# Attention's output projection in rounded high and low parts for heads 0 to 2, with one raw weight buffer in place of two

## The chip, the cores and the metric

The kernel runs on one NeuronCore of one Trainium2 chip. The metric is the device time of one execution in microseconds (us), lower is better; the time of a kernel is the median of its runs. The engines are TensorE (PE in the profile, its weight loads PEld), VectorE (DVE), ScalarE (ACT), GpSimd (POOL) and the DMA queues, which SyncE (SP) and ScalarE issue to.

## The reference

One block of a small model on x of 128 rows by 512, in float32:

```python
x = x + attention(layernorm(x), ctx, Wq, Wk, Wv, Wo)   # 16 query heads of 96, 4 key/value heads, 2048 + 128 keys
x = x + mamba(layernorm(x), W_in, conv_w, Wx, Wdt, A, D, W_out)
x = x + ffn(layernorm(x), gate, up, down)              # int weights, zero points and scales by groups of 128
```

Attention has four key/value heads ("heads" from here on), each shared by four query heads (G = 4). For each of them `out = softmax(q k^T / sqrt(96)) v`, and the sixteen outputs of 96 columns are multiplied by the output matrix Wo (512 x 1536).

## The kernel before, in words

The kernel is written with a stream of instructions for each engine and counting semaphores between them; an engine's stream runs strictly in the order written. Matrix products of attention are made in three passes: an operand is rounded to the type fp32r (the high part, written by ScalarE), the rest is the low part (VectorE subtracts), and `mm3` adds high by high, high by low and low by high. A plain fp32 matmul is one call in the code and shows as two MATMUL records in the profile.

After the key and value projections comes the loop that this case is about: 72 steps `s`, of which 68 (`NT`) are four heads of 17 key tiles (`KT`), and `LAG = 4` more drain it. With `h, t = s // 17, s % 17`, a step holds:

- TensorE: scores of tile s (mm3, three matmuls with 512 columns), then what `step_extra[s]` lists, then the value product of tile s - 4 (three matmuls more, summed in one bank per head). Scores of s need the low part of s - 3 (three score banks).
- `step_extra`: "mx" (maxima of the next head's scores, nine in each of the first three heads), "nm", "sm" (softmax sums of the head before, at t = 5), and "pr", the projection of the head before, in two halves at t = 8 and t = 11, each with two products of 96 rows by 512 columns into two banks, which VectorE scales and adds to `x_res`.
- ScalarE: the exponential twice (once rounded, to PH, L565, once exact, in place, L566). At t = 3 of the next head it waits for `head_done` and copies the head's output from its bank to `o_raw` (L572). The first value product of the next head (at t = 4) waits for that copy, as it overwrites the bank.
- VectorE: the extras' maxima or sums, then the low part PL (L845).

After the loop the last head is projected (`sm`, `pr` 3,0 and 3,1), the rows are normalised, and the mamba part follows.

SyncE issues nearly all loads in one written order. Around the loop it is: eight weight units for the feed-forward part (rows of zero points and scales, each load into a slot that GpSimd must have used up before, as GpSimd dequantises the weights in the background), then the output matrix of heads 0 and 1 into `WO[0]` and `WO[1]`, then for each h = 0 to 3:

```python
sp_q.wait_ge(q["head_done"], h + 1)
... # w_gate, three units, w_up, w_dn
while unit < by_pool and owner[unit] == h:
    load_unit()                      # waits until GpSimd has used up the slot
if h + 2 < KV:
    sp_q.wait_ge(*projected(h))
    load(WO[h % 2][:], A["wo"][:, (h + 2) * G:(h + 3) * G, :], f"wo_in{h % 2}")
```

There are eight units for each of h = 0, 1 and 2 and none for h = 3. ScalarE issues `w_inu` (2 MB) after the copy of head 2's output, and `w_ing` (two times 1 MB), `w_x` and `w_dt` after that of head 3.

Of the kernel before, what the change touches and what calls it, by code (L numbers as in the profile page):

```python
# [5 lines left out]
F32 = mybir.dt.float32  # L6
F32R = mybir.dt.float32r
I32 = mybir.dt.int32
ALU = mybir.AluOpType
ACT = mybir.ActivationFunctionType  # L10
# [42 lines left out]
def build(nc, A, out):  # L53
    with ExitStack() as ctx:
# [17 lines left out]
        class Row:  # L72
# [53 lines left out]
        att.at += 3 * G * T * 4  # L126
        PH = [att.put(f"PH{i}", [P, G * T], F32R) for i in range(NP)]
        PL = [att.put(f"PL{i}", [P, G * T], F32R) for i in range(NP)]
        WO = [att.put(f"WO{i}", [HD, G, D]) for i in range(2)]
        rows_at = att.at  # L130
        w_gate3 = att.put("w_gate3", [P, I])
        w_up3 = att.put("w_up3", [P, I])
        o_raw_at = att.at
        o_raw = att.put("o_raw", [HK, G * T])


        ZB = D * 4
# [49 lines left out]
        scores = [banks[0], banks[1], banks[3]]  # L187

        names = (
            "x_in wk_in wv_in wo_in0 wo_in1 wout_in winu_in wing_in wing_late wx_in par_in ctx_in0 ctx_in1 wq_in0 wq_in1 "  # L190
            "zs_in0 zs_in1 zs_in2 zs_in3 zs_in4 zs_in5 zs_in6 zs_in7 zs_in8 zs_in9 zs_in10 zs_in11 zs_in12 zs_in13 wgate_in wup_in wdn_in out_done "
            "consts pads stat_ok rstd_ok xn_ok wk_split wv_split ctx_split wraw_free wq_free raw_free "
            "kv_filled kv_high kv_free aux_filled0 aux_filled1 aux_free0 aux_free1 q_high xT_copy wk_high "
# [58 lines left out]
        def projected(h):  # L252

            pair, k = aux_of(("pr", h, 1))
            return aux_filled[pair], k + 1
# [79 lines left out]
        def _(sp_q):  # L335
            def load(dst, src, s):
                sp_q.dma_start(dst, src).then_inc(q[s], 16)
# [45 lines left out]
            load(w_up3[:].bitcast(I32), A["up_w"][:, KD - 1, :], "wup_in")  # L383
            while unit < FIRST:
                load_unit()
            load(WO[0][:], A["wo"][:, 0:G, :], "wo_in0")
            load(WO[1][:], A["wo"][:, G:2 * G, :], "wo_in1")

            for h in range(KV):
                sp_q.wait_ge(q["head_done"], h + 1)  # L390
                if h < KD - 1:
                    load(w_gate[:, h, :].bitcast(I32), A["gate_w"][:, h, :], "wgate_in")
                    for _ in range(3):
                        load_unit()
                    load(w_up[:, h, :].bitcast(I32), A["up_w"][:, h, :], "wup_in")
                if h == KV - 1:
                    sp_q.wait_ge(q["wing_in"], 16)
                    sp_q.wait_ge(q["wing_late"], 16)
                    sp_q.wait_ge(q["wx_in"], 48)
                    for m in range(2):  # L400
                        load(w_out[m][:], A["w_out"][:, 3 * m:3 * m + 3, :], "wout_in")
                lo, hi = down_tiles(h)
                load(w_dn[:, lo:min(hi, IT - 1), :].bitcast(I32), A["down_w"][:, lo:min(hi, IT - 1), :], "wdn_in")
                if hi == IT:
                    load(w_dnx[:].bitcast(I32), A["down_w"][:, IT - 1:IT, :], "wdn_in")
                while unit < by_pool and owner[unit] == h:
                    load_unit()
                if h + 2 < KV:
                    sp_q.wait_ge(*projected(h))
                    load(WO[h % 2][:], A["wo"][:, (h + 2) * G:(h + 3) * G, :], f"wo_in{h % 2}")  # L410
            sp_q.wait_ge(*projected(KV - 1))
            load(w_out[2][:], A["w_out"][:, 6:DT, :], "wout_in")
            load_unit()
# [76 lines left out]
        def _(act):  # L490
# [66 lines left out]
            for s in range(NT + LAG):  # L557
                h, t = s // KT, s % KT
                if s < NT:
                    act.wait_ge(q["s_filled"], s + 1)  # L560
                    if s == 0:
                        act.wait_ge(q["kv_filled"], kv_items_upto(NCH - 1))
                    if s >= NP:
                        act.wait_ge(q["pv_ok"], s - LAG)
                    act.activation(PH[s % NP][:], scores[s % 3][:, :], ACT.Exp, scale=SCALE)  # L565
                    act.activation(scores[s % 3][:, :], scores[s % 3][:, :], ACT.Exp, scale=SCALE).then_inc(q["exp_ok"], 1)  # L566
                if s >= LAG and (s - LAG) % KT == KT - 1:
                    hd = (s - LAG) // KT
                    act.wait_ge(q["head_done"], hd + 1)
                    if hd >= 1:  # L570
                        act.wait_ge(*projected(hd - 1))
                    act.activation(o_raw[:], banks[2][0:HK, :], ACT.Copy).then_inc(q["o_raw_ok"], 1)  # L572
                    if hd == KV - 2:
                        act.dma_start(w_inu[:], A["w_in"][:, :, 0:DI]).then_inc(q["winu_in"], 16)
                    elif hd == KV - 1:
                        act.wait_ge(*scaled(max(u for u in range(len(units)) if slots[u] == 0)))
                        for dst, src, done in ((w_ing[0][:], A["w_in"][:, :, DI:DI * 3 // 2], "wing_in"),
                                               (w_x[:], A["w_x"], "wx_in"),
                                               (w_dt[0:R, :], A["w_dt"], "wx_in"), (w_dt[R:R + 1, :], A["dt_bias"], "wx_in"),
                                               (w_ing[1][:], A["w_in"][:, :, DI * 3 // 2:2 * DI], "wing_late")):  # L580
                            act.dma_start(dst, src).then_inc(q[done], 16)
                for item in step_extra[s]:
                    if item[0] == "nm":
                        evac_aux(item)
# [115 lines left out]
        def _(dve):  # L700
# [135 lines left out]
            for s in range(NT + LAG):  # L836
                h, t = s // KT, s % KT
                for item in step_extra[s]:
                    if item[0] in ("mx", "sm", "pr"):
                        take_aux(item)  # L840
                if s < NT:
                    dve.wait_ge(q["exp_ok"], s + 1)
                    if s >= NP:
                        dve.wait_ge(q["pv_ok"], s - LAG)
                    dve.tensor_tensor(PL[s % NP][:], scores[s % 3][:, :], PH[s % NP][:].bitcast(F32),  # L845
                                      ALU.subtract).then_inc(q["pl_ok"], 1)
            take_aux(("sm", KV - 1))
            take_aux(("pr", KV - 1, 0))
            take_aux(("pr", KV - 1, 1))
# [134 lines left out]
        def _(pe):  # L984
# [11 lines left out]
            def start_aux(item):  # L996
# [36 lines left out]
                elif item[0] == "sm":  # L1033
                    h = item[1]
                    pe.wait_ge(q["o_raw_ok"], h + 1)
                    for g in range(G):
                        last = pe.transpose(a[:, g:g + 1], o_raw[HD:HK, g * T:(g + 1) * T], one[HD:HK, :])
                elif item[0] == "pr":
                    _, h, half = item
                    if half == 0:  # L1040
                        pe.wait_ge(q[f"wo_in{h % 2}"], 16 * (h // 2 + 1))
                    for m, bk in enumerate((a, b)):
                        g = 2 * half + m
                        last = pe.matmul(bk[:, :], o_raw[0:HD, g * T:(g + 1) * T], WO[h % 2][:, g, :],  # L1044
                                         start=True, stop=True)
                        if h == KV - 1 and m == 0:
                            last.then_inc(q["tail_ok"], 1)
                last.then_inc(aux_filled[pair], 1)
# [340 lines left out]
```

## Time and profile before

| | |
|---|---|
| time, median of 3 runs | 370.17 us (369.14 to 370.29) |
| the profiled execution | 371.35 us |
| its span | 369.6 us |
| mean granted clock of TensorE | 0.975 |
| TensorE busy | 339.3 us (92%) |
| VectorE busy | 250.8 us (68%) |
| ScalarE busy | 185.6 us (50%) |
| GpSimd busy | 178.6 us (48%) |
| output matrix loads | 4 of 768 KB |

The span is the time from the first to the last recorded instruction of the profiled execution, and that execution took 1.75 us more than its span. Busy shares are means over stages with different limits; they don't say which engine sets the end in one stage.

### The profile page before, as it was taken

How to read it: one execution, taken by the hardware profiler on the slowest of the kernel's cores; microseconds unless marked ns; L12 is line 12 of the kernel's file. 1: busy time of each engine (PE TensorE's matmuls, PEld its weight loads, DVE VectorE, ACT ScalarE, POOL GpSimd, SP SyncE). 2: the span in 40 equal slices, each digit the busy share in tenths (PEclk: the TensorE clock that was granted, in tenths of full speed). 3: DMA queues.
4: the chain of work that ended last, by engine and by line, in shares of the span. 5: the costliest groups of instructions: out<-in, count | busy, mean ns of one | idle time of the engine just before them, and what ended most of it. 6: DMA issues, size and time to landing. Idle time of an engine off the chain costs nothing.

```text
span 369.6 us, 5618 instructions
## 1 busy us (share of the span) xinstructions
PE 339.3 (92%) x2053; PEld 288.0 (78%) x2053; DVE 250.8 (68%) x401; ACT 185.6 (50%) x445; POOL 178.6 (48%) x139
## 2 busy tenths in 40 slices
PE   3999899999999999999999999879877687999996
PEld 2899899999878777777776766879876575879962
DVE  2836554756779687867874554563889999758940
ACT  4245433335366764576567564555599767121000
POOL 1565657579026751995887188420044577200000
PEclk9999999999999999999999999996968999999999
DMA  7544301200086479988864986884007000075000
GB/s 270 172 155 142 128 17 59 70 2 2 0 272 128 126 170 317 275 168 251 355 190 128 333 335 170 273 319 165 2 0 228 2 2 0 2 233 222 2 0 28
DMA packets 25725, 52.79 MB, mean 143 GB/s; under 512 B 3009, under 2 KB 17473, under 8 KB 25186
## 3 DMA queue, kind: packets, MB, share of 16 engines
q1 hardware_dynamic: 23920, 47.84, 42.0%
q10 hardware_dynamic: 1778, 4.59, 3.7%
q8 instruction: 16, 0.26, 0.3%
q14 instruction: 11, 0.09, 0.1%
HBM read 52.16 MB, written 0.26 MB: 142 GB/s over the span
## 4 chain that ended last, share of the span: by engine, by line
PE 76%; DVE 13%; issue 4%; ACT 3%; POOL 2%; POOLq 1%; DMA 1%; DVEq 0%; ACTq 0%
PE bank L987 15%; PE bank L989 14%; PE bank L988 14%; PE bank L1269 7%; DVE dBu L919 5%; PE bank L1023 4%; PE bank L1044 3%; PE bank L1252 3%; PE bank L1012 2%; PE bank L1193 2%; DVE dBu L925 2%; PE bank L1239 2%; PE bank L1160 2%; PE bank L1073 1%; DVE u_c L865 1%
## 5 line engine op out<-in xcount | busy, mean ns | idle before, releaser
L845 DVE TENSOR_TENSOR PL<-bank,PH 128x512 fp32r<-128x512 f32 x68 | 46.5, 688 | 24.1 <-ACT bank L566 20.3
L565 ACT ACTIVATE PH<-bank 128x512 fp32r<-128x512 f32 x68 | 40.7, 599 | 42.6 <-PE bank L989 42.5
L480 POOL TENSOR_TENSOR dBu<-B_b,du 128x2048 f32<-128x2048 f32 x6 | 27.2, 4537 | 43.4 <-DVE dBu L925 43.4
L776 DVE TENSOR_REDUCE part_max<-bank 128x2 f32<-128x512 f32 (+1 forms) x72 | 44.1, 656 | 3.5 <-PE bank L1023 3.3
L1239 PE MATMUL bank<-dBu,ident 128*128 128x128 f32 x256 | 35.0, 301 | 6.8 <-DVE dBu L925 6.6
L566 ACT ACTIVATE bank<-bank 128x512 f32<-128x512 f32 x68 | 40.3, 593 | 0.0
L1239 PEld LDWEIGHTS bank<-dBu,ident 128*128 128x128 f32 x256 | 33.4, 213 | 8.3 <-DVE dBu L925 7.9
L659 ACT ACTIVATE bank<-delta,a_par 128x127 f32<-128x127 f32 x112 | 33.1, 351 | 8.2 <-DVE dBu L919 8.2
L448 POOL TENSOR_SCALAR HH<-c_raw 128x1024 fp32r<-128x1024 f32 x7 | 19.4, 2772 | 25.2 <-PE bank L989 21.7
L919 DVE TENSOR_TENSOR_SCAN dBu<-bank,dBu 128x1024 f32<-128x1024 f32 x14 | 31.3, 2272 | 0.0
L987 PE MATMUL bank<-PH,VH 128*97 128x512 f32 x68 | 29.7, 437 | 0.0
L987 PE MATMUL bank<-QH,KH 97*128 97x512 f32 x68 | 27.5, 404 | 1.2 <-DVE PL L845 0.4
L987 PE MATMUL bank<-HH,WKH 128*128 128x256 f32 x96 | 27.8, 289 | 0.6 <-PE bank L1012 0.3
L822 DVE TENSOR_TENSOR KL<-bank,KH 32x256 fp32r<-32x256 f32 (+4 forms) x45 | 20.7, 460 | 11.0 <-ACT KH L547 10.0
L988 PE MATMUL bank<-HL,WKH 128*128 128x256 f32 x96 | 27.1, 283 | 0.0
L989 PE MATMUL bank<-HH,WKL 128*128 128x256 f32 x96 | 27.1, 283 | 0.0
L989 PE MATMUL bank<-QH,KL 97*128 97x512 f32 x68 | 26.8, 394 | 0.0
L988 PE MATMUL bank<-QL,KH 97*128 97x512 f32 x68 | 26.8, 394 | 0.0
L988 PE MATMUL bank<-PL,VH 128*97 128x512 f32 x68 | 26.7, 393 | 0.0
L989 PE MATMUL bank<-PH,VL 128*97 128x512 f32 x68 | 26.7, 393 | 0.0
L547 ACT ACTIVATE KH<-bank 32x256 fp32r<-32x256 f32 (+4 forms) x45 | 18.4, 408 | 16.2 <-PE bank L989 13.4
L450 POOL TENSOR_TENSOR HL<-c_raw,HH 128x1024 fp32r<-128x1024 f32 x8 | 19.1, 2390 | 9.2 <-ACT HH L538 8.6
(168 smaller groups left out, 793.3 us busy)
## 6 DMA issues: line engine op xcount, KB each, us to landing
c_raw<-in_ctx SPq DMA_DIRECT2D x8, 512.0 KB, 5.1
w_gate<-in_gate_w SPq DMA_DIRECT2D x4, 896.0 KB, 4.7
w_up<-in_up_w SPq DMA_DIRECT2D x4, 896.0 KB, 10.0
w_raw<-in_wq SPq DMA_DIRECT2D x4, 768.0 KB, 5.4
WO<-in_wo SPq DMA_DIRECT2D x4, 768.0 KB, 8.1
w_dn<-in_down_w SPq DMA_DIRECT2D x3, 768.0 KB, 11.9
w_inu<-in_w_in ACTq DMA_DIRECT2D x1, 2048.0 KB, 13.7
w_ing<-in_w_in ACTq DMA_DIRECT2D x2, 1024.0 KB, 10.7
```

Source lines behind the costliest of these rows:

```text
L480: pool.tensor_tensor(dBu[i % 3][:], B_b[:], du[:, i:i + 1, :].to_broadcast([P, N, T]), ALU.mult).then_inc(q["dBu_pool"], 1)
L565: act.activation(PH[s % NP][:], scores[s % 3][:, :], ACT.Exp, scale=SCALE)
L566: act.activation(scores[s % 3][:, :], scores[s % 3][:, :], ACT.Exp, scale=SCALE).then_inc(q["exp_ok"], 1)
L659: last = act.activation(decay(i, part)[:, m % (N // 2), 1:T], delta[:, i, 1:T], ACT.Exp, scale=a_par[:, i, m:m + 1])
L776: last = dve.tensor_reduce(part_max[:, 2 * m:2 * m + 2, j], bk[:, 0:2 * w].rearrange("p (g t) -> p g t", g=2), AX_X, ALU.max)
L845: dve.tensor_tensor(PL[s % NP][:], scores[s % 3][:, :], PH[s % NP][:].bitcast(F32), ALU.subtract).then_inc(q["pl_ok"], 1)
L919: dve.tensor_tensor_scan(flat, decay(i, part).rearrange("p n t -> p (n t)"), flat, 0.0, ALU.mult, ALU.add).then_inc(q["scan_ok"], 1)
L987: pe.matmul(dst, wh, xh, start=start, stop=False)
L988: pe.matmul(dst, wh, xl, start=False, stop=False)
L989: return pe.matmul(dst, wl, xh, start=False, stop=stop)
L1239: last = pe.matmul(banks[6 + i % 2][:, 0:T], ident[:], dBu[i % 3][:, m, :], start=False, stop=(m == N - 1))
L1269: last = pe.matmul(banks[2 * (m % 2) + side][:, c * T:(c + 1) * T], w_row(kind, k4)[:, i * P:(i + 1) * P], x_T[:, k4, :], start=(k4 == 0), ...
```

## The change

For heads 0, 1 and 2 the projection is no longer a plain fp32 product but an `mm3` of rounded parts, as the other products of attention. The last head's stays as it was. There are now three tiles for the output matrix in the place of two, `WOH` (high), and one place shared by `WO` (raw) and `WOL` (low, written over the raw part). New are, in each of heads 1 to 3 of the loop (for the head before it):

- ScalarE, after the exponentials of t = 0, 1, 2, 3: a wait for the load of the output matrix, and the rounding of its quarter t into `WOH`; and at t = 3, ahead of that, the rounding of `o_raw` into `o_high`.
- VectorE, after the low part of t = 1, 2, 3, 4: the quarter's low part into `WOL`; at t = 5 the low part of `o_raw`, in its place.
- TensorE: six fp32r matmuls for each half of the projection in place of two fp32 matmuls, after waits for `wo_low` and `ol_ok`.
- SyncE: only head 0's output matrix is loaded ahead of the loop of h. That of head h + 1 is loaded at the end of pass h, after the projection of head h, which now holds for h = 2 as well.

```diff
-        WO = [att.put(f"WO{i}", [HD, G, D]) for i in range(2)]
+        WOH = att.put("WOH", [HD, G, D], F32R)
+        wo_at = att.at
+        WO = att.put("WO", [HD, G, D])
+        WOL = at(wo_at, "WOL", [HD, G, D], F32R)
...
+        o_low = at(o_raw_at, "o_low", [HD, G * T], F32R)
+        o_high = att.put("o_high", [HD, G * T], F32R)
...
-            load(WO[0][:], A["wo"][:, 0:G, :], "wo_in0")
-            load(WO[1][:], A["wo"][:, G:2 * G, :], "wo_in1")
+            load(WO[:], A["wo"][:, 0:G, :], "wo_in")
...
-                if h + 2 < KV:
+                if h + 1 < KV:
                     sp_q.wait_ge(*projected(h))
-                    load(WO[h % 2][:], A["wo"][:, (h + 2) * G:(h + 3) * G, :], f"wo_in{h % 2}")
+                    load(WO[:], A["wo"][:, (h + 1) * G:(h + 2) * G, :], "wo_in")
...
                     act.activation(o_raw[:], banks[2][0:HK, :], ACT.Copy).then_inc(q["o_raw_ok"], 1)
+                    if hd < KV - 1:
+                        act.wait_ge(q["o_raw_ok"], hd + 1)
+                        act.activation(o_high[:], o_raw[0:HD, :], ACT.Copy).then_inc(q["oh_ok"], 1)
...
+                if 1 <= h and s < NT and t < G:
+                    act.wait_ge(q["wo_in"], 16 * h)
+                    if h >= 2:
+                        act.wait_ge(*projected(h - 2))
+                    act.activation(WOH[:, t, :], WO[:, t, :], ACT.Copy).then_inc(q["wo_high"], 1)
...
+                if 1 <= h and s < NT and 1 <= t <= G:
+                    dve.wait_ge(q["wo_high"], G * (h - 1) + t)
+                    dve.tensor_tensor(WOL[:, t - 1, :], WO[:, t - 1, :], WOH[:, t - 1, :].bitcast(F32),
+                                      ALU.subtract).then_inc(q["wo_low"], 1)
+                if 1 <= h and s < NT and t == LAG + 1:
+                    dve.wait_ge(q["oh_ok"], h)
+                    dve.tensor_tensor(o_low[:], o_raw[0:HD, :], o_high[:].bitcast(F32), ALU.subtract).then_inc(q["ol_ok"], 1)
...
-                    if half == 0:
-                        pe.wait_ge(q[f"wo_in{h % 2}"], 16 * (h // 2 + 1))
+                    if half == 0 and h == KV - 1:
+                        pe.wait_ge(q["wo_in"], 16 * KV)
+                    elif half == 0:
+                        pe.wait_ge(q["wo_low"], G * (h + 1))
+                        pe.wait_ge(q["ol_ok"], h + 1)
                     for m, bk in enumerate((a, b)):
                         g = 2 * half + m
-                        last = pe.matmul(bk[:, :], o_raw[0:HD, g * T:(g + 1) * T], WO[h % 2][:, g, :],
-                                         start=True, stop=True)
+                        c = slice(g * T, (g + 1) * T)
+                        if h < KV - 1:
+                            last = mm3(bk[:, :], o_high[:, c], o_low[:, c], WOH[:, g, :], WOL[:, g, :], True, True)
+                            continue
+                        last = pe.matmul(bk[:, :], o_raw[0:HD, c], WO[:, g, :], start=True, stop=True)
```

## Rows read from the trace of the kernel before

**Rows 1.** The page's busy times: microseconds (share of the span) and instructions of each engine
```profile
PE 339.3 (92%) x2053; PEld 288.0 (78%) x2053; DVE 250.8 (68%) x401; ACT 185.6 (50%) x445; POOL 178.6 (48%) x139
```

**Rows 2.** The page's chain that ended last, by engine
```profile
PE 76%; DVE 13%; issue 4%; ACT 3%; POOL 2%; POOLq 1%; DMA 1%; DVEq 0%; ACTq 0%
```

**Rows 3.** The chain in order of time, 130 to 155: start, length, what
```profile
144.47 0.23 PE bank L989
144.71 1.72 PE bank L1044 x4
```

**Rows 4.** Timeline at the start of head 1, ScalarE and TensorE: start, length, what
```profile
130.42 0.59 ACT L566 ACTIVATE bank<-bank 128x512 f32<-128x512 f32 x1
...
131.73 0.60 ACT L565 ACTIVATE PH<-bank 128x512 fp32r<-128x512 f32 x1 [0.72 <-PE bank L989]
...
132.22 0.59 ACT L566 ACTIVATE bank<-bank 128x512 f32<-128x512 f32 x1
...
136.24 0.60 ACT L572 ACTIVATE o_raw<-bank 97x512 f32<-97x512 f32 x1 [0.18 <-PEq L1125]
...
137.51 0.39 PE L987 MATMUL bank<-PH,VH 128*97 128x512 f32 x1
```

**Rows 5.** SyncE's queue in order of time, 120 to 240: issues
```profile
131.45 1.37 SPq L337 DMA_DIRECT2D WO<-in_wo  x2
...
163.91 0.43 SPq L337 DMA_DIRECT2D WO<-in_wo  x1
...
189.85 0.43 SPq L337 DMA_DIRECT2D WO<-in_wo  x1
...
229.01 1.97 SPq L337 DMA_DIRECT2D rows_c<-in_up_s  x1
```

**Rows 6.** Tile WO, issue to landing, windows 130:150, 160:180 and 186:200
```profile
DMA to landing us min/median/max: 8.7/9.8/10.9
...
DMA to landing us min/median/max: 7.1/7.1/7.1
...
DMA to landing us min/median/max: 7.5/7.5/7.5
```

**Rows 7.** Groups: ScalarE from SBUF to SBUF, by form, and VectorE's PL
```profile
L601 ACT ACTIVATE g_s<-g_s 128x512 f32<-128x512 f32 x2 | 1.3, 630 | 0.1
...
L845 DVE TENSOR_TENSOR PL<-bank,PH 128x512 fp32r<-128x512 f32 x68 | 46.5, 688 | 24.1 <-ACT bank L566 20.3
```

**Rows 8.** Timeline at the starts of heads 2 and 3, ScalarE and TensorE
```profile
162.98 0.59 ACT L566 ACTIVATE bank<-bank 128x512 f32<-128x512 f32 x1
...
170.07 0.40 PE L987 MATMUL bank<-PH,VH 128*97 128x512 f32 x1
...
195.55 0.59 ACT L566 ACTIVATE bank<-bank 128x512 f32<-128x512 f32 x1
...
196.45 0.60 ACT L565 ACTIVATE PH<-bank 128x512 fp32r<-128x512 f32 x1 [0.30 <-PE bank L989]
...
200.98 0.44 PE L987 MATMUL bank<-PH,VH 128*97 128x512 f32 x1
```

**Rows 9.** Timeline of TensorE behind the loop: the last head's projection
```profile
226.63 3.70 PE L1044 MATMUL bank<-WO,o_raw 96*128 96x512 f32 x8
```

**Rows 10.** Transfers issued from 224 to 250, and tile w_ing: us to landing
```profile
rows_c<-in_up_s SPq DMA_DIRECT2D x1, 224.0 KB, 10.1
...
DMA to landing us min/median/max: 8.8/10.7/12.5
```

**Rows 11.** Windows: busy by engine (instructions), granted clock, DMA share, GB/s
```profile
268.00:270.00 2.00, 0.59 (x2) 0.48 (x2) 1.13 (x3) 1.97 (x7) 0.00 (x0) 0.86 0.00 0
270.00:271.00 1.00, 0.24 (x2) 0.09 (x1) 1.00 (x2) 1.00 (x4) 0.00 (x0) 0.50 0.00 0
...
276.00:277.00 1.00, 1.00 (x9) 1.00 (x9) 0.97 (x3) 0.97 (x3) 0.61 (x1) 0.87 0.00 0
```

**Rows 12.** Transfers of the whole execution: the key weights' load
```profile
w_raw<-in_wk SPq DMA_DIRECT2D x1, 768.0 KB, 4.6
```

More of the change, by code:

```diff
@@ L189, in build @@
         names = (
-            "x_in wk_in wv_in wo_in0 wo_in1 wout_in winu_in wing_in wing_late wx_in par_in ctx_in0 ctx_in1 wq_in0 wq_in1 "
+            "x_in wk_in wv_in wo_in wo_high wo_low oh_ok ol_ok wout_in winu_in wing_in wing_late wx_in par_in ctx_in0 ctx_in1 wq_in0 wq_in1 "
             "zs_in0 zs_in1 zs_in2 zs_in3 zs_in4 zs_in5 zs_in6 zs_in7 zs_in8 zs_in9 zs_in10 zs_in11 zs_in12 zs_in13 wgate_in wup_in wdn_in out_done "
```

## The prediction

> **What bounds the kernel now.** I read the page's busy times first: TensorE is busy for 92% of the span, ScalarE for 50% [rows 1]. A busy share names no bound, so next the chain that ended last: 76% of it is TensorE, 3% ScalarE, 1% DMA [rows 2]. In order of time, the attention loop (from 102 to 225 us) is an unbroken run of matmuls; ScalarE idles behind them. So passes taken from TensorE there count one for one, and other engines have slack of some length. The question of this case is whether the work and above all the waits put into ScalarE's stream fit that slack. For that I read three timelines at the same places: ScalarE and TensorE at the starts of heads 1, 2 and 3 [rows 4, 8], and SyncE's issues [rows 5], with the time that a load of the output matrix takes [rows 6].
>
> **TensorE's gain.** A half of a projection holds the chain for 1.72 us, and an fp32r matmul of 512 columns for 0.23 [rows 3]. Six of those are 1.40 us, so a half gains 0.32, and the six halves of heads 0 to 2 gain 1.9 us. The Trainium skill ("FP8 and Floating Point Precision", section TensorE Precision Notes) says that true fp32 takes four passes; three in place of four would give a quarter of 1.72, 0.43 us for a half and 2.6 in all. The trace has the pass itself, and the sum goes by it.
>
> **The work on ScalarE and VectorE.** ScalarE gets 4 roundings of 512 columns and one of `o_raw` for a head; from SBUF to SBUF 512 columns take 0.63, and instructions follow each other a little sooner than their durations (the exponentials start 0.49 apart, each 0.6 long), so I count 0.6 for one and 1.1 for a pair of exponentials [rows 4, 7]. VectorE gets 5 subtractions of about 0.69, the time of PL, and has 24 us of idle before its 68 PL, most of it for ScalarE [rows 7]. Where ScalarE is in time both are hidden: the low part of step s is wanted by the scores of s + 3, over 4 us later. What is not slack is `o_raw`: the value product at t = 4 waits for it, and it ended at 136.84, 0.67 before that product started at 137.51 [rows 4]. ScalarE must therefore get through three roundings, three pairs and the copy, 3 x 0.6 + 3 x 1.1 + 0.6 = 5.7 us, plus some 0.1 of semaphores, from the moment that it may start on quarter 0 to the moment of that product. I call this 5.8 below.
>
> **Head 1: the load comes too late.** ScalarE is through the exponentials of step 17 at 131.0 [rows 4], and now waits there for head 0's output matrix. That load is issued at 131.45 [rows 5], because SyncE issues it behind units that wait for GpSimd. Before, it wasn't wanted until 144.7. Nothing lets it be earlier. Single loads of it took 7.1 and 7.5 us, two together 8.7 and 10.9 [rows 6]; now only one is issued here, so 7.3: it lands at 138.75. ScalarE stands until then; behind it stand exponentials 18 to 20 and the copy, TensorE has no low part 18 for the scores of 21, nor the freed bank. The value product starts at 138.75 + 5.8 = 144.5 in place of 137.5: **+7.0** (8.4 if the load takes 8.7). TensorE then has its work in line, and low parts and maxima come in time again.
>
> TensorE stands idle for most of 136.2 to 144.5. In the trace, after 266.7 to 270 with little work its granted clock fell from 2.4 to 1.2 GHz and came back at 276, five microseconds after dense work began [rows 11]. A fall in this gap would end near or a little past the restart. I take 1.3 us (0 to 3): **+1.3**.
>
> **Head 2: nothing.** SyncE's pass 0 starts at the end of head 0, ahead of the stall, and its pace is GpSimd's, so its load stays at 163.91 or comes sooner and lands by 171.0 [rows 5, 6]. ScalarE gets there at 163.57 [rows 8] + 8.3 - 0.64 = 171.2. Where maxima stand beside the scores it has pauses of some 0.7 between the exponentials [rows 4], 0.3 where not, which take the three roundings, and `o_raw` ends before its product. 0 (0 to 1).
>
> **Head 3.** Pass 1 of SyncE starts at the end of head 1, so it shifts with TensorE. Its load lands, in the times of before, at 189.85 + 7.5 = 197.35 [rows 5, 6]; ScalarE is there at 196.14 - 0.64 = 195.5. The value product can start at 197.35 + 5.8 = 203.15; it would have been at 200.98 - 0.64 = 200.34 [rows 8]. That is +2.8, less a little as pass 0's load no longer lies in front of pass 1: **+2.5**. Without any wait for the load it is still 195.5 + 5.8 - 200.34 = 1.0, as this head has no maxima and ScalarE's pauses are only 0.3 [rows 8]. Bounds 1 to 4.
>
> **The last head's load, the largest term.** Head 3's matrix was loaded at 189.85. Now it is issued at the end of pass 2, behind all eight units of h = 2. The last of them, with an issue of 1.97, ends at 231.0 in the trace [rows 5]. ScalarE's 2.5 us of delay also put off `w_inu`, which shares the DMA engines with the rows that GpSimd waits for, so GpSimd may start some 2 us sooner: between 227.2 and 231, I take 229. At that time ScalarE's queue issues 2.4 MB, and the small transfer issued at 229.01 took 10.1 us, the two of `w_ing` 8.8 and 12.5 [rows 10]. The bounds are 7.1 (alone) and 12.5; I take 10, as its nearest neighbour: landing at 239 (234.3 to 243.5). The projection, now in TensorE's stream itself waiting, was at 226.63 [rows 9], and would come at 226.63 + 2.5 - 0.64 = 228.5. So TensorE stands for **+10.5** (5.8 to 15). Late behind it are the sum into `x_res`, the norm and all of the mamba part, which has no slack against it: the chain runs through it.
>
> After ten idle microseconds the clock will be at its low level. The projection's four products, 3.44 us of matmuls, then take up to 6.9, less if the clock comes back within: **+2.5** (0 to 3.4). Later matmuls follow `hold_clock` and a norm as before.
>
> The Trainium skill ("DMA: Bandwidth & Descriptors", section Issuing engines are not separate DMA queues) has SyncE's and ScalarE's transfers on the same 16 engines; the 10.1 us of a 224 KB transfer beside `w_ing` agree.
>
> **Sum.** 7.0 + 1.3 + 0 + 2.5 + 10.5 + 2.5 - 1.9 = 21.9 us. On the profiled execution of 371.35 (span 369.6 and 1.75 around it) that is 393.2, on the median of 370.17 it is **392.0 us**. The likeliest case's own range is 384 to 401, from the bounds above, not all at one end.
>
> **The rivals.**
> - *Loads are quick.* A load of the same 768 KB took 4.6 us [rows 12]. Then head 1's lands at 136.05 and costs 136.05 + 5.8 - 137.5 = 4.3, too short for the clock; head 3's is in time (1.0); the last lands at 233.6, after the projection is wanted at 227.0: 6.6, and 1.0 for the clock: 4.3 + 1.0 + 6.6 + 1.0 - 1.9 = 11.0, 381.2 us. Against it: the output matrix has never landed in under 7.1 in this loop [rows 6], and the last meets more traffic. Chance 0.12. The Trainium skill ("DMA: Bandwidth & Descriptors", section Anatomy of one DMA) gives about 2 us plus the bytes at 436 GB/s, 3.8 us as an estimate, which is this case and a little less; the trace doesn't agree in this stage, with 7.1 to 10.9.
> - *The tail's load is in time.* If GpSimd's units of h = 2 were some 9 us sooner, the largest terms would go: 370.2 + 7.0 + 1.3 + 2.5 - 1.9 = 379.1 us. For it: GpSimd idles there for a transfer. Against: that idle is for rows behind `w_gate` and `w_inu`, moved by 2 us at most. Chance 0.05.
> - *Still slower.* Every load at its longest: head 1 8.4, clock 3, head 3 4, tail 15 and 3.4: 31.9 more, 402.1 us or above. Chance 0.08.
> - *Faster, the other side.* Only the passes reach the end: 370.2 - 1.9 = 368.3 us. It decides only if head 0's matrix were landed when ScalarE gets to it at 131.0, and the last one at 227; the first is issued after that moment. Chance 0.02. That the waits happen to cancel the gain, or the change does nothing, 369.1 to 371.3: 0.01.
>
> The forecast has the rest, 0.72. The range of 8 in 10 is 381 to 401: it takes in the quick loads' edge and leaves the tail rival and most of the top out. 0.3% (1.1 us) is about what a measurement of this kernel can tell from no change. Faster 0.02, same 0.01, slower 0.97.
>
> **What would show it.** In the changed kernel's timeline: ScalarE idle from 131.0 to about 138.8 with its rounding `WOH` released by the DMA of `WO`; TensorE's first value product of head 1 near 144.5; a low granted clock for some microseconds about there; head 2's `WOH` with no wait over 1 us; head 3's with a wait of 1 to 2; a `WO` issue as the last of SyncE's pass 2, and the last projection released by its DMA some ten microseconds after `hold_clock`. Six halves of the projection at 1.40 in the chain. The prediction is wrong if the load lands by 136, if ScalarE's catching up is much shorter than 5.8 us (the copy of `o_raw` is what to look at), or if the last `WO` is issued before 220 in the times of before.

## The result and the profile after

The changed kernel takes **392.97 us** (median of four runs, 391.82 to 395.55), the kernel before 370.02 beside it (369.14 to 370.29): a ratio of 1.063 (95% interval 1.058 to 1.069), slower by 23 us. The forecast was 392.0. Now and then an execution takes over 1.5% longer than the fastest of its kernel; the ratios here leave these out, the medians hold all.

The page of the changed kernel, first the busy times, then the granted clock in 40 slices, then the chain by engine:

```profile
PE 344.7 (88%) x2065; PEld 293.4 (75%) x2065; DVE 261.2 (67%) x416; ACT 192.9 (49%) x460; POOL 181.1 (46%) x139
...
PEclk9999999999899968999998899599887999999999
...
PE 58%; DMA 14%; DVE 11%; POOL 7%; issue 4%; ACT 4%; SPq 1%; POOLq 1%; DVEq 0%; PEldq 0%; ACTq 0%
```

Against [rows 1, 2]: TensorE has fewer passes to make, yet its busy time rose by 5.4 us, since some of the work ran at the low clock (the digits 6 and 5 in the middle). Its part of the chain fell from 76% to 58%, and the part of DMA has come from 1% to 14%. The same chain in order of time, with the pieces that are not matmuls of the loop (start, length, what):

```profile
129.79 7.80 DMA WO<-in_wo
...
207.74 0.43 SPq L342
208.22 5.83 DMA rows_b<-in_gate_s
...
217.90 12.42 DMA rows_b<-in_gate_s
...
237.32 8.74 DMA WO<-in_wo
246.19 6.93 PE bank L1070 x8
```

The output matrix stands in it twice, ahead of head 1's value product and ahead of the last projection. What is between the two matters too: the chain goes to the second load over GpSimd and the rows it waits for (12.42 us for a transfer of 224 KB), not over TensorE. The last load is issued at the end of pass 2, and the pace of that pass is GpSimd's.

ScalarE at the starts of heads 1 and 3 (start, length, line, operation, the idle time before it and what ended it), against [rows 4, 8]:

```profile
129.53 0.59 ACT L570 ACTIVATE bank<-bank 128x512 f32<-128x512 f32 x1
137.61 0.63 ACT L593 ACTIVATE WOH<-WO 96x512 fp32r<-96x512 f32 x1 [7.48 <-DMA WO<-in_wo]
...
142.15 0.59 ACT L576 ACTIVATE o_raw<-bank 97x512 f32<-97x512 f32 x1
...
206.66 0.63 ACT L593 ACTIVATE WOH<-WO 96x512 fp32r<-96x512 f32 x1 [3.17 <-DMA WO<-in_wo]
```

TensorE at the same places and at the last projection:

```profile
139.98 0.73 PE L1006 MATMUL bank<-QH,KH 97*128 97x512 f32 x1 [4.76 <-DVE PL L857]
142.88 0.71 PE L1006 MATMUL bank<-PH,VH 128*97 128x512 f32 x1 [0.46 <-ACT o_raw L576]
...
211.94 0.71 PE L1006 MATMUL bank<-PH,VH 128*97 128x512 f32 x1 [1.93 <-ACT o_raw L576]
...
238.67 0.91 PE L1013 MATMUL bank<-ident 128*128 128x128 f32 x6
246.19 6.91 PE L1070 MATMUL bank<-WO,o_raw 96*128 96x512 f32 x8 [6.28 <-DMA WO<-in_wo]
```

ScalarE's wait has become TensorE's: 4.76 for a low part that could not be made, then 0.46 for the copy of `o_raw`. The last projection waits 6.28 us for its matrix and takes 6.91 in place of 3.70 [rows 9], at the low clock. The window rows of the changed kernel (busy time of each engine and number of instructions, granted clock, DMA share, GB/s) show how long the clock stays down:

```profile
139.00:140.00 1.00, 0.02 (x1) 0.02 (x1) 0.77 (x2) 1.00 (x3) 0.00 (x0) 1.00 0.95 330
140.00:141.00 1.00, 1.00 (x3) 0.82 (x4) 0.78 (x2) 1.00 (x3) 0.00 (x0) 0.54 0.85 154
...
149.00:150.00 1.00, 1.00 (x6) 0.98 (x5) 0.31 (x2) 0.92 (x2) 1.00 (x1) 0.50 0.53 199
150.00:151.00 1.00, 1.00 (x5) 0.71 (x4) 1.00 (x2) 0.17 (x1) 0.86 (x3) 0.84 1.06 256
...
212.00:214.00 2.00, 2.00 (x5) 1.51 (x6) 0.59 (x1) 1.87 (x4) 0.00 (x0) 0.50 0.72 150
...
218.00:219.00 1.00, 1.00 (x5) 0.73 (x4) 0.04 (x1) 0.86 (x2) 1.00 (x1) 0.71 0.80 320
...
244.00:246.00 2.00, 0.00 (x0) 0.00 (x0) 0.00 (x0) 0.55 (x2) 1.15 (x2) 0.50 1.01 291
```

After the stop in head 1 TensorE is busy from 140 on, but for the 0.46 us, at 1.2 GHz (0.50) until 150.3. The same comes after the shorter stop in head 3, from 211.9 until about 218.6.

Where the 21.3 us between the profiled executions (spans 369.6 and 390.9) came from is read at marks that both traces have: the copy of the next head's maxima at the start of heads 1 to 3, the first matmul of `hold_clock` behind the loop, the last projection, and the first transposes of the norm behind it.

| start of | before | after | the stretch ahead grew by |
|---|---|---|---|
| head 1 | 127.90 | 127.02 | -0.9 |
| head 2 | 160.47 | 168.48 | +8.9 |
| head 3 | 193.06 | 200.37 | -0.7 |
| `hold_clock` | 225.46 | 238.67 | +5.9 |
| last projection | 226.63 | 246.19 | +6.35 |
| transposes | 233.38 | 256.16 | +3.2 |
| end | 369.6 | 390.9 | -1.5 |

### The profile page after: what moved, and what is told of

Read it like the earlier page. It is cut to its first block, busy times and chain, and to the rows that moved or that the text cites. A ratio compares the mean times of both kernels' runs of the same rounds, so it can differ in the third digit from the quotient of the medians.

```text
span 390.9 us, 5680 instructions
## 1 busy us (share of the span) xinstructions
PE 344.7 (88%) x2065; PEld 293.4 (75%) x2065; DVE 261.2 (67%) x416; ACT 192.9 (49%) x460; POOL 181.1 (46%) x139
## 3 DMA queue, kind: packets, MB, share of 16 engines
q1 hardware_dynamic: 23920, 47.84, 38.3%
## 4 chain that ended last, share of the span: by engine, by line
PE 58%; DMA 14%; DVE 11%; POOL 7%; issue 4%; ACT 4%; SPq 1%; POOLq 1%; DVEq 0%; PEldq 0%; ACTq 0%
PE bank L1006 11%; PE bank L1008 10%; PE bank L1007 10%; DMA rows_b<-in_gate_s 8%; PE bank L1294 6%; DVE dBu L938 5%; DMA WO<-in_wo 4%; PE bank L1277 3%; PE bank L1042 3%; PE bank L1031 2%; DVE dBu L944 2%; PE bank L1218 2%; PE bank L1070 2%; POOL w_gate L475 1%; PE bank L1264 1%
## 5 line engine op out<-in xcount | busy, mean ns | idle before, releaser
L1264 PE MATMUL bank<-dBu,ident 128*128 128x128 f32 x256 | 33.3, 291 | 6.7 <-DVE dBu L944 6.6
L1264 PEld LDWEIGHTS bank<-dBu,ident 128*128 128x128 f32 x256 | 31.6, 204 | 8.3 <-DVE dBu L944 7.8
L1006 PE MATMUL bank<-QH,KH 97*128 97x512 f32 x68 | 28.9, 426 | 7.0 <-DVE PL L857 6.5
L1006 PE MATMUL bank<-PH,VH 128*97 128x512 f32 x68 | 28.9, 424 | 2.4 <-ACT o_raw L576 2.4
L1008 PE MATMUL bank<-QH,KL 97*128 97x512 f32 x68 | 28.5, 418 | 0.0
L1007 PE MATMUL bank<-QL,KH 97*128 97x512 f32 x68 | 28.4, 418 | 0.0
L1007 PE MATMUL bank<-PL,VH 128*97 128x512 f32 x68 | 27.9, 410 | 0.0
L1008 PE MATMUL bank<-PH,VL 128*97 128x512 f32 x68 | 27.7, 407 | 0.0
L551 ACT ACTIVATE KH<-bank 32x256 fp32r<-32x256 f32 (+4 forms) x45 | 18.3, 408 | 15.1 <-PE bank L1008 13.4
L1042 PEld LDWEIGHTS bank<-KH,QH 96*128 96x128 f32 x144 | 23.1, 201 | 2.6
```

Source lines behind the costliest of these rows:

```text
L1006: pe.matmul(dst, wh, xh, start=start, stop=False)
L1007: pe.matmul(dst, wh, xl, start=False, stop=False)
L1008: return pe.matmul(dst, wl, xh, start=False, stop=stop)
L1042: last = pe.matmul(bk[:, (g % 2) * w:(g % 2 + 1) * w], QH[0:HD, h, g * T:(g + 1) * T], KH[0:HD, h, lo:hi], start=True, stop=True)
L1264: last = pe.matmul(banks[6 + i % 2][:, 0:T], ident[:], dBu[i % 3][:, m, :], start=False, stop=(m == N - 1))
```

## The experiments

The theory: three waits for the one buffer (head 1, head 3, tail) and the low clock behind each make the loss; the arithmetic itself gives back what the passes promise. The rivals are that the added work of ScalarE and VectorE costs on its own, and that the stalls do not add up. All kernels were timed beside the kernel before (medians 370.73 us for the first four, 370.54 for the next four, 370.61 for the last three). Ratios are to it, with their 95% intervals. Edits are against the changed kernel, except where another is named, and ... marks what is cut from them.

### e1: the passes alone

The kernel before, with both `WO` buffers and their loads and none of the work of ScalarE and VectorE; the projections of heads 0 to 2 are `mm3` of tiles that are there already, in the same shape (so the real projection of these heads is left out). The edit is against the kernel before.

```diff
+                        if h < KV - 1:
+                            kc = slice(g * P, (g + 1) * P)
+                            last = mm3(bk[:, :], KH[0:HD, h + 1, kc], KL[0:HD, h + 1, kc], QH[0:HD, h + 1, :],
+                                       QL[0:HD, h + 1, :], True, True)
+                            continue
```

> The kernel before, with only TensorE's part of the change: the projection halves of heads 0 to 2 are three fp32r passes each product, fed from tiles that lie ready (keys and queries of the running head) in place of the attention output and the output matrix, so the projection itself is left out for these heads. No rounding, no new wait, the loads as before. Theory (the passes are the gain, the waits the loss): 368.1 us, 1.9 less, with 1.40 for a half in the chain. A quarter of each half, as four passes to three would give: 367.4. If the loop's end were set by ScalarE or VectorE: 370.0.

Measured: 368.71 us, 0.9954 (0.9935 to 0.9973). By the ratio the passes are worth 1.7 us (1.0 to 2.4 by its interval), 0.28 for a half. The term of -1.9 stands.

### e2: one raw buffer alone

The kernel before, with the one buffer and the loads of the change, the old fp32 projection and none of the roundings; `WO_gap` only keeps the addresses behind it. The edit is against the kernel before.

```diff
-        WO = [att.put(f"WO{i}", [HD, G, D]) for i in range(2)]
+        WO = att.put("WO", [HD, G, D])
+        att.put("WO_gap", [HD, G, D])
...
-            load(WO[0][:], A["wo"][:, 0:G, :], "wo_in0")
-            load(WO[1][:], A["wo"][:, G:2 * G, :], "wo_in1")
+            load(WO[:], A["wo"][:, 0:G, :], "wo_in0")
...
-                if h + 2 < KV:
+                if h + 1 < KV:
                     sp_q.wait_ge(*projected(h))
-                    load(WO[h % 2][:], A["wo"][:, (h + 2) * G:(h + 3) * G, :], f"wo_in{h % 2}")
+                    load(WO[:], A["wo"][:, (h + 1) * G:(h + 2) * G, :], "wo_in0")
...
-                        pe.wait_ge(q[f"wo_in{h % 2}"], 16 * (h // 2 + 1))
+                        pe.wait_ge(q["wo_in0"], 16 * (h + 1))
```

> The kernel before, with only the loads' part of the change: one raw buffer, the four loads where the changed kernel has them, plain fp32 products, no rounding. Theory (the last load behind the units of pass 2 is late by itself): the first three are wanted at t = 8 and hidden, the last lands some 12 us after the projection wants it and costs 3 more for the clock: 385 us. Rival (the rounding work makes the loss): 370.

Measured: 389.92 us, 1.0533 (1.0501 to 1.0565). The loop is as before: `hold_clock` starts at 225.30, before at 225.46. All the loss is behind it:

```profile
243.67 6.14 PE L1044 MATMUL bank<-WO,o_raw 96*128 96x512 f32 x8 [17.13 <-DMA WO<-in_wo]
```

Its last load, issued at 230.87, took 12.7 us. ScalarE had issued the 2 MB of `w_ing` from 225.4 on, and this transfer stood behind them; the window 224 to 250 of its DMA view:

```profile
w_ing<-in_w_in ACTq DMA_DIRECT2D x2, 1024.0 KB, 12.7
...
WO<-in_wo SPq DMA_DIRECT2D x1, 768.0 KB, 12.7
```

In the changed kernel the loop is late, `w_ing` with it, and the last `WO` goes ahead of it, issued at 237.32 and 8.7 us to landing. ScalarE's first issue of `w_ing` there:

```profile
238.66 0.56 ACTq L588 DMA_DIRECT2D w_ing<-in_w_in  x1
```

So the tail alone costs 19 us, and the whole change only 3 more by the medians, 4 by the ratios. The earlier stalls are partly time that the tail would have waited anyway. My 385 had the tail too cheap.

### e3: head 0's matrix loaded early

```diff
-            while unit < FIRST:
+            while unit < 4:
                 load_unit()
             load(WO[:], A["wo"][:, 0:G, :], "wo_in")
+            while unit < FIRST:
+                load_unit()
```

> The changed kernel, with head 0's output matrix loaded four units sooner, the other loads as they are. Theory: head 1's stall goes (9.6 us with its clock), but then ScalarE gets to head 2's rounding at about 163 in the times of before, where the load of pass 0, whose pace is GpSimd's, lands at 168 to 171: a new stall of 5 to 8 there, with the clock 7.5 to 9. Sum 390 to 392. Rival (each stall stands by itself): 393.0 - 9.6 = 383.4. Rival (ScalarE's work in head 1 is the loss, not the wait): 393.

Measured: 395.45 us (391.1 to 397.0), 1.0645 (1.0592 to 1.0698), no gain at all where 1 to 3 us were expected (390 to 392). Head 1's stall is gone (`o_raw` is copied by 136.89, before by 136.84), but the wait turns up in head 2 and in the tail. Who waited for `WO` in this kernel (us in all, times):

```profile
  PE bank L1072: 15.1, 1
  ACT WOH L595: 5.9, 1
```

The last load was issued at 234.80 and took 13.0. What the removal of one stall of a shared buffer saved was lost again at the next two.

### e4: the clock held through the tail's wait

```diff
             start_aux(("sm", KV - 1))
+            hold_clock(25)
             start_aux(("pr", KV - 1, 0))
```

> The changed kernel, with 25 more idle matmuls (50 records, 6 us) between the last head's softmax sums and its projection, while TensorE waits for the load. Theory (the low clock behind the wait costs 3.2): 389.8 us, the last projection at 3.7 in place of 6.9. Rival (the clock is no part of it, the slow products are from memory traffic): 393, with the products at 6.9.

Measured: 392.83 us (390.03 to 394.66), 1.0606 (1.0561 to 1.0652): beside 392.97 there is no difference to be told. The row does show the clock's part:

```profile
249.34 3.60 PE L1070 MATMUL bank<-WO,o_raw 96*128 96x512 f32 x8
```

The projection takes 3.60 in place of 6.91, so 3.3 us of the loss are the low clock. But the dummy matmuls ran until 249.3, while the matrix (issued at 239.10, 7.9 us) had landed by 247.0: 2.2 of the 3.3 were given back, and 0.9 more went because the matrix landed that much later than in the changed kernel (246.06). In this execution heads 1 and 3 took 1.8 and 2.0 us longer. The mechanism is shown by the row, not by the time.

### e5: the last matrix loaded early

The load of pass 2 behind its fourth unit of eight, not behind the last.

```diff
+                early = (13, 22, 28)[h] if h == 2 else 0
                 while unit < by_pool and owner[unit] == h:
                     load_unit()
-                if h + 1 < KV:
+                    if unit == early:
+                        sp_q.wait_ge(*projected(h))
+                        load(WO[:], A["wo"][:, (h + 1) * G:(h + 2) * G, :], "wo_in")
+                if h + 1 < KV and not early:
```

> The changed kernel, with the last head's output matrix loaded in pass 2 behind its fourth unit in place of the eighth, all else as it is. Theory (the late last load): the wait of 6.3 and the 3.2 of slow products behind it go, the stalls of heads 1 and 3 stay: 383 to 385 us. Rival (the end is set by something else that comes late with it, as the ScalarE loads or GpSimd): 390 or more.

Measured: 387.48 us, 1.0455 (1.0422 to 1.0489). The tail's wait is gone:

```profile
243.07 0.41 PE L1060 MATMUL bank<-one,o_raw 1*128 1x1 f32 x4
243.40 3.70 PE L1074 MATMUL bank<-WO,o_raw 96*128 96x512 f32 x8
```

But only 5.5 us came back of the 9.5 that wait and clock had, less than the theory and more than the rival had it. Heads 1 and 3 were longer here (44.1 and 39.0 us from mark to mark, 41.5 and 38.3 in the changed kernel; head 1's load took 8.5), and now everything lost in the heads reaches the end. Another 1.7 us went behind the transposes, where the profiled executions differ that much among themselves.

### e6: all four matrices loaded early

The moves of e3 and e5 together, and the same for passes 0 and 1 (`if h in [0, 1, 2]`, ahead of the last 3, 2 and 4 units): loads issued at 115.2, 153.8, 187.2 and 215.9.

> The changed kernel, with all four loads of the output matrix issued sooner (behind 4 units; then in each pass behind the projection that frees the buffer, ahead of the last 3, 2 and 4 units). All rounding and subtracting stays. Theory (the waits are the loss, the added work costs 1.0 at the start of head 3 alone): 370.2 - 1.9 + 1.0 = 369.3 us, 368.5 to 371. Rival (ScalarE's and VectorE's added work is a good part of the loss): 375 or more.

Measured: 370.60 us, 0.9999 (0.9978 to 1.0019). No instruction waits for `WO`; the first rounding of head 1 and the last projection, without a wait, and the loads' times:

```profile
131.03 0.61 ACT L599 ACTIVATE WOH<-WO 96x512 fp32r<-96x512 f32 x1
...
227.63 3.70 PE L1076 MATMUL bank<-WO,o_raw 96*128 96x512 f32 x8
...
DMA to landing us min/median/max: 5.3/7.6/10.5
```

The arithmetic is that of the changed kernel, with the same one raw buffer, so **the 23 us are all of them the place of the loads**. By the medians 1.9 us over e1 are left, by the ratios 1.7, about as much as the passes gain. From mark to mark head 1 takes 32.9 and head 2 33.5 us, in e1 31.9 and 31.9. TensorE's waits for VectorE's maxima in the loop, which e1 does not have (us in all, times, longest):

```profile
PE bank L1048 <- DVE part_max L794: 0.7, 2, 0.4
PE bank L1012 <- DVE part_max L794: 0.7, 2, 0.5
```

With 0.4 for `o_raw` these are 1.8 us, so most of the rest looks like the price of the added work on VectorE and ScalarE. But e6 differs from e1 in the place of the loads too, and no run has that alone.

### e7: the roundings late

Quarters rounded at t = 4 to 7, behind the copy of `o_raw`; each half of the projection waits for its own two low parts.

```diff
-                if 1 <= h and s < NT and t < G:
+                if 1 <= h and s < NT and 4 <= t < 4 + G:
...
-                    act.activation(WOH[:, t, :], WO[:, t, :], ACT.Copy).then_inc(q["wo_high"], 1)
+                    act.activation(WOH[:, t - 4, :], WO[:, t - 4, :], ACT.Copy).then_inc(q["wo_high"], 1)
...
-                        pe.wait_ge(q["wo_low"], G * (h + 1))
+                        pe.wait_ge(q["wo_low"], G * h + 2 * half + 2)
```

> The changed kernel, with its loads where they are, but the rounding of the output matrix four steps later (ScalarE at t = 4 to 7, VectorE at t = 5 to 8, each projection half waiting for its two quarters only). Theory: heads 1 to 3 have their load in time within 1 us, only the last load is late, as it was alone with one raw buffer (389.9), less the passes of two heads: 388.5 us. If the stalls of heads 1 and 3 and that of the tail simply added up: 393.0 - 9.6 - 6.5 = 377.

Measured: 391.06 us (388.65 to 395.04), 1.0528 (1.048 to 1.0577). The stalls in the heads are gone (1.7 us of waiting for `WO` in all, though heads 1 and 2 take 35.3 and 34.0 us), `hold_clock` starts at 228.47, 10 us sooner than in the changed kernel, and the end is the same:

```profile
244.24 6.67 PE L1070 MATMUL bank<-WO,o_raw 96*128 96x512 f32 x8 [14.53 <-DMA WO<-in_wo]
```

The last load was issued at 231.13 and took 13.0. With e2 and e3 this is the third kernel in which the tail takes what the heads give.

### e8: the roundings late and the last matrix early

The edits of e7 and e5.

> Both: the rounding four steps later and the last load behind the fourth unit of pass 2. Theory: no stall is left and the passes' gain comes through: 370.2 - 1.9 = 368.3 us, 367.5 to 370. Rival (VectorE, with its subtractions now beside projection and maxima, comes late for the scores): 371 to 374.

Measured: 375.46 us, 1.0139 (1.0109 to 1.0169), above the rival's range too. Both waits for `WO` are gone (0.3 us is left), and yet it is 4.9 us over e6. In part this is because the roundings now meet the maxima and the projection on VectorE. VectorE around the first half of the projection, then TensorE:

```profile
143.09 1.25 DVE L865 TENSOR_TENSOR WOL<-WO,WOH 96x512 fp32r<-96x512 f32 x1
144.26 1.27 DVE L792 TENSOR_REDUCE part_max<-bank 128x2 f32<-128x512 f32 x2
145.46 0.67 DVE L861 TENSOR_TENSOR PL<-bank,PH 128x512 fp32r<-128x512 f32 x1
146.05 1.59 DVE L865 TENSOR_TENSOR WOL<-WO,WOH 96x512 fp32r<-96x512 f32 x1
```

```profile
144.43 0.47 PE L1010 MATMUL bank<-WOH,o_high 96*128 96x512 f32 x1 [0.66 <-issue]
...
152.21 0.50 PE L1010 MATMUL bank<-WOH,o_high 96*128 96x512 f32 x1 [0.89 <-DVE part_max L792]
```

From 139.5 to 152 VectorE has no pause over 0.21 us, and TensorE waits for it: at 152.21 by name, at 144.43 by the times, since `WOL` ends at 144.34 (the profile names no releaser there). So VectorE's slack here is small, and by e6 and e8 the change's own place of the roundings, ahead of this stretch, is the better one. By the marks the three heads account for 2.0 us of the difference; the rest is not explained.

### e9: only head 0's matrix late

e6 without the edit of e3, so the early place for all but the first load.

> As the run with all four loads early (370.6 us), but with the first load back where the changed kernel has it, behind eight units. Theory: head 1's stall and its low clock alone, 9.6 to 12 us by the distance between two of ScalarE's copies in three profiled executions: 380 to 383 us. Rival (the stall is absorbed later once the tail is free): 376 or less.

Measured: 380.40 us, 1.0287 (1.0234 to 1.0341). This is head 1's stall alone: 9.8 us over e6 by the medians, 10.7 by the ratios, as the theory had it.

```profile
138.41 0.63 ACT L597 ACTIVATE WOH<-WO 96x512 fp32r<-96x512 f32 x1 [8.28 <-DMA WO<-in_wo]
```

### e10: one raw buffer, the last matrix early

e2 with the move of e5.

```diff
                 while unit < by_pool and owner[unit] == h:
                     load_unit()
+                    if h == 2 and unit == 28:
+                        sp_q.wait_ge(*projected(h))
+                        load(WO[:], A["wo"][:, (h + 1) * G:(h + 2) * G, :], "wo_in0")
-                if h + 1 < KV:
+                if h + 1 < KV - 1:
```

> The run with one raw buffer, plain products and no rounding (389.9 us), with only the last load moved to behind the fourth unit of pass 2. Theory (one load's place is all of that loss): 370.5 us, 369.5 to 372. Rival (one buffer in place of two costs by itself): 375 or more.

Measured: 373.47 us, 1.0081 (1.0053 to 1.011). Of e2's 19.2 us, 16.3 went by moving one load. The 2.9 that are left were not expected: the theory had 0, and its rival 4.5 or more. Its profiled execution was the longest of nine (377.63); in it the load was issued at 215.71 and took 13.9 us, and TensorE waited 3.2 for it:

```profile
229.77 6.29 PE L1047 MATMUL bank<-WO,o_raw 96*128 96x512 f32 x8 [3.19 <-DMA WO<-in_wo]
```

Whether the median's executions had a part of this wait stays open. A load 11 us ahead of its use was not safe here.

### e11: the roundings spread, all matrices early

e6 with the quarters of heads 0 and 1 rounded at t = 4, 7, 10 and 12 and their projection halves at t = 13 and 14, those of head 2 at 4 to 7 with halves at 10 and 12, to keep the subtractions away from each other. The later projections also free the buffer later, so that the loads of passes 0 and 1 stand one and two units further back than in e6, and each half waits for its own two low parts.

```diff
+                early = (14, 24, 28)[h] if h < KV - 1 else 0
...
-            if h >= 1 and t in (LAG + 4, LAG + 7):
+            if h >= 1 and t in pr_at(h):
...
+def pr_at(h):
+    return (13, 14) if h < KV - 1 else (10, 12)
...
+def round_at(h):
+    return (4, 7, 10, 12) if h < KV - 1 else (4, 5, 6, 7)
```

> All loads early, and VectorE's new work put beside steps without maxima: in heads 1 and 2 the quarters are rounded at t = 4, 7, 10, 12 and their low parts made a step later, with the projection halves at t = 13 and 14; in head 3 rounded at 4 to 7, projected at 10 and 12. Theory (with the waits gone, what keeps the run with early loads 1.9 us over the passes alone is VectorE's place among the maxima): 368.5 us, 367.5 to 369.5. Rival (that work costs wherever it stands, as GpSimd holds up subtractions between SBUF tiles): 370 to 371.

Measured: 380.73 us median (375.44 to 382.92), 1.0182 (1.0135 to 1.023), a clear miss against both the theory and the rival. In its fastest execution, which is the profiled one, the first half of the projection waited 1.83 us, heads 1 and 2 took 34.0 and 34.5 us, and the last projection waited 0.6 for its load (issued at 219.2, 10.9 us). `WOL` took 0.68 us in the middle of twelve here, 1.06 in e6, so the subtractions themselves were shorter; what made the loss is open, as the halves and the loads were moved with them. No version that computes the whole block beat the kernel before; e6 is level with it.

| kernel | head 1 | head 2 | head 3 | wait of the last projection | median us |
|---|---|---|---|---|---|
| before | 32.6 | 32.6 | 32.4 | none | 370.0 |
| after | 41.5 | 31.9 | 38.3 | 6.3 | 393.0 |
| e1 | 31.9 | 31.9 | 31.8 | none | 368.7 |
| e2 | 32.6 | 32.6 | 32.4 | 17.1 | 389.9 |
| e3 | 32.1 | 39.5 | 32.1 | 15.1 | 395.5 |
| e5 | 44.1 | 31.9 | 39.0 | none | 387.5 |
| e6 | 32.9 | 33.5 | 32.1 | none | 370.6 |
| e7 | 35.3 | 34.0 | 32.2 | 14.5 | 391.1 |
| e8 | 34.2 | 34.1 | 32.2 | none | 375.5 |
| e9 | 42.0 | 32.0 | 32.2 | none | 380.4 |

Lengths are from mark to mark in the profiled execution, head 3's to `hold_clock`.

## Why the prediction came out, and which of its terms did not

The time (392.0 against 392.97) and the sign were right, and the likeliest case was the one that came. Several terms were not of the forecast size, and they offset each other, in part for a reason and in part by luck.

**Passes, -1.9.** Right: -1.7 in e1, and in the changed kernel six matmuls from 153.26 to 154.64, 1.38 us for a half that took 1.72 [rows 3]. The Trainium skill ("FP8 and Floating Point Precision", TensorE Precision Notes) has fp32 at four passes, which with every pass of equal length would have given 2.6; that is outside e1's interval of 1.0 to 2.4, if narrowly, and the row's own price was nearer.

**Head 1's stall, +7.0.** Right in place and size: the value product came 5.4 us later with the head starting 0.9 sooner, +6.3. The load took 7.8 us where 7.3 was counted, and ScalarE's catching up from the landing to the product 5.3 where 5.8 was. The profiled executions of e4, e5 and e9, which have the same head 1, give 8.3, 8.0 and 7.1 for this term, so it is 6.3 to 8.3.

**The clock behind it, +1.3.** Too small. The rest of head 1's 9.6 us (41.46 against e1's 31.86) is 3.3: 1.2 GHz lasted until 150.3, some ten us of full work, where [rows 11] had made me expect it to end about the restart. 3.3 is just over my bound of 3. The row used came from a different stretch, and in it the clock came back five us after the work did; at half the speed those alone are 2.5 us, so the 1.3 was low by its own row. In e4, e5 and e9 the rest of head 1 over e1 is 3.1, 4.2 and 3.1. e9 has the two terms together without the rest: 9.8 us, forecast 8.3.

**Head 2, nothing.** Right: 31.89 us, e1's 31.91.

**Head 3, +2.5, and no clock term.** The place was right (a wait of 3.17 of ScalarE's rounding for the load; the prediction had named 1 to 2). Against e1 the head cost 6.5 us, more than its upper bound of 4: some 3.6 is the later value product and 2.9 what came behind it, at the low clock from 211.9 to 218.6. That a TensorE stop of a few microseconds also brings the clock down was **the step that failed**: only the ten-microsecond gap of the tail and that of head 1 had been given a clock term.

**The tail's load, +10.5.** The landing was right almost to the row: forecast 239 in the times of before, measured 237.32 + 8.74 - 7.31 (the shift at head 3) = 238.75. That it is so close is luck: the issue came 1.0 later than counted and the load took 1.3 less than the 10, which were for a load behind `w_ing`, while it went ahead of it. The wait was not 10.5 but 6.3, since the projection came to it 4 us later than forecast, and that is head 3's 6.5 in place of 2.5. So the good sum has a reason: **the end is set by the landing of the last load, and what head 3 loses once SyncE's pass 2 runs comes off the tail's wait.** Nor do the terms add up in the other direction: by the forecast's own sum a kernel without the heads' stalls takes 392.0 - 7.0 - 1.3 - 2.5 = 381.2, and e7, which is nearly that kernel, took 391.1 (10 us sooner at `hold_clock`, within 2 us at the end), since the last load then stands behind `w_ing` and takes 13.0 in place of 8.7. e2 and e3 show the same. The rival in which the tail's load is in time was put at 379.1; e5 is that kernel, and it took 387.5, with all of the low clock of heads 1 and 3 in it.

The Trainium skill ("DMA: Bandwidth & Descriptors", Issuing engines are not separate DMA queues) has the transfers of both issuers run on the same 16 engines and interleave. The traces agree: the same 768 KB took 8.7 us issued ahead of `w_ing` and 12.7 to 13.0 behind it. The fit by which the prediction estimates 3.8 us for a load is one that the Trainium skill ("DMA: Bandwidth & Descriptors", Anatomy of one DMA) gives for transfers that GpSimd issues; the loads here are SyncE's, and none of them took under 5.0 us.

**The low clock on the last projection, +2.5.** 3.2 by the timelines, 3.3 by e4.

**Work hidden on ScalarE and VectorE, 0.** In the changed kernel nothing shows against it (head 2). Once the stalls are gone 1.9 us show (e6 against e1, with the reservation made there), so the "faster" rival of 368.3 was not reached even with every load in time: 370.6. This was not in the prediction. The 1.5 us that the rest of the kernel behind the transposes gave back are within what the profiled executions differ by there, 134.7 to 137.3 us.

## What to carry to other kernels

When two buffers become one, price the place of each load in its queue first, and the arithmetic after: here the same arithmetic cost 23 us with the loads at the end of each pass and nothing with them two to four units earlier. Do not add up stalls that wait for one chain of loads; ask which landing sets the end, and what the load will stand behind if the engine comes sooner. A wait put in an engine's stream ahead of its other work costs the wait, the catching up, and TensorE's low clock behind it, which here was half as much again and more (3.3 on 6.3 us, 2.9 on 3.6).

## What the runs showed of the hardware that was not expected

**A subtraction whose two inputs are in SBUF gets up to 2.5 times longer while GpSimd works.** In e6 `WOL` takes 0.67 to 1.70 us, each of the same shape, where `PL` (one input in PSUM) stays at 0.68. VectorE, then GpSimd at the same time:

```profile
134.10 1.44 DVE L867 TENSOR_TENSOR WOL<-WO,WOH 96x512 fp32r<-96x512 f32 x1
...
141.85 0.67 DVE L867 TENSOR_TENSOR WOL<-WO,WOH 96x512 fp32r<-96x512 f32 x1
```

```profile
133.84 1.15 POOL L476 TENSOR_TENSOR w_up<-w_up,rows_a 128x448 int32<-128x448 int32 x1 [1.39 <-DMA rows_a<-in_up_s]
135.06 0.91 POOL L479 CAST w_up<-w_up 128x448 f32<-128x448 int32 x1
```

The first, begun at 134.10, ends at 135.54, that is 0.55 after GpSimd's TENSOR_TENSOR (134.99) and so nearly a `WOL` of its own behind it; the one of 0.67 falls into GpSimd's pause from 141.14 to 142.60. GpSimd's cast, 0.56 us elsewhere, took 0.91 beside the first. The Trainium skill ("SBUF — State Buffer", SBUF: two separate sides) states that a VectorE instruction with two SBUF inputs and a GpSimd instruction that reads SBUF take one shared pair of ports, each for the whole of the instruction. The trace agrees. I had priced all five subtractions by `PL`; that this is what makes e6's 1.9 us is likely, but was argued, not shown.

**The clock stayed low under full work.** 1.2 GHz for some ten us in head 1 and nearly seven in head 3, with no wait of TensorE's over 0.46 us in them after the restart. TensorE's wait ahead of it was 4.76 us in head 1; in head 3 there were two, of 1.79 and 1.93.

**The time of one load moves by a factor of almost three.** 768 KB of the output matrix took 5.0 us at the least (e5, issued at 164) and 13.9 at the most (e10's longest execution, issued at 216); in e3 and e7 it took 13.0.
